# Context attention of a fused two-layer block: first round turned four token tiles at a time, second scores by block-diagonal keys, one bias addition moved

### What is the reference?

```python
fused = bitnet_linear(text_embeddings, W_txt, b_txt)
inv_sqrt_e = 1.0 / math.sqrt(e)
for Wa, ba in ((W_att0, b_att0), (W_att1, b_att1)):
    kv = bitnet_linear(image_embeds, Wa, ba)
    k = jnp.concatenate([kv, kv], axis=-1)
    scores = jnp.einsum('bse,bpe->bsp', fused, k) * inv_sqrt_e
    attn = jax.nn.softmax(scores, axis=-1)
    fused = fused + 0.1 * jnp.einsum('bsp,bpe->bse', attn, k)
avg_img = jnp.mean(image_embeds, axis=1, keepdims=True)
concatenated = jnp.concatenate([fused, jnp.broadcast_to(avg_img, (b, s, e))], axis=-1)
h = jax.nn.relu(bitnet_linear(concatenated, W_f1, b_f1))
return bitnet_linear(h, W_f2, b_f2)      # the caller: x = x + tanh(g_xattn[1]) * this
```

### Which lines change?

The attention of round 0 of a half (four tiles of 32 columns, 128 together) goes to a tile of its own, `at0`, and is turned by a single transpose; ScalarE evicts 128 columns for a half and not 512. The scores product then takes the 128 rows (tile, context row) against a 128x128 matrix `k01` that holds the small matrix four times on its diagonal: one product for a half, not four. To build it, `kA4` holds the keys of round 0 four times side by side (a copy on VectorE, in `second_context(1)`), `keys01` writes the small matrix on four groups of partitions, and VectorE multiplies it by a mask of the blocks (`vmask`). Since the second turn still wants both attentions side by side, VectorE copies `at0` into `at`. The bias addition to `xs` now stands ahead of the second half of `fused`. The new tiles lie in `oT` and `qT`.

```diff
@@ -173,7 +173,10 @@
         cq2 = sb("cq2", [P, B, 2, M], F16)
         visT, imgT = sb("visT", [P, B * M]), sb("imgT", [P, B * M])
         kA, kR = sb("kA", [P, 2, B * M]), sb("kR", [2 * M, B, P])
-        k01 = sb("k01", [M, B, M])
+        k01 = oT[:, 0:B * P].rearrange("p (b n) -> p b n", b=B)
+        at0T = qT[:, 0:B * P]
+        at0 = qT[:, B * P:2 * B * P].rearrange("p (t m) -> p t m", m=M)
+        kA4 = oT[:, B * P:2 * B * P].rearrange("p (b t m) -> p b t m", b=B, m=M)
         avg, a16, aq = sb("avg", [P, B]), sb("a16", [P, B], F16), sb("aq", [P, B], F16)
         amh = sb("amh", [P, 3])
         t16, tq = sb("t16", [P, B * N], F16), sb("tq", [P, B * N], F16)
@@ -531,9 +534,10 @@
                         evac(sc1[:, b * HT:(b + 1) * HT], score_pairs(b)[:, :, 1]).then_inc(s["sc1_ready"], 1)
                 for b in range(B):
                     act.wait_ge(s["atT_psum"], B * r + b + 1)
-
-                    nc.scalar.activation(half(atT[0:M * (r + 1)], b), bank[2 + b][0:M * (r + 1), :], ACT.Copy,
-                                         scale=(1.0, 0.1)[r]).then_inc(s["atT_ready"], 1)
+                    if r == 0:
+                        evac(at0T[:, b * P:(b + 1) * P], bank[2 + b][:, 0:P]).then_inc(s["atT_ready"], 1)
+                    else:
+                        nc.scalar.activation(half(atT, b), bank[2 + b][0:2 * M, :], ACT.Copy, scale=0.1).then_inc(s["atT_ready"], 1)
             act.wait_ge(s["cat_inv"], 1)
             nc.scalar.activation(half(t16, 1), bank[5][:], ACT.Identity, scale=inv[:, 4:5],
                                  bias=C("round")).then_inc(s["cat16_ready"], 1)
@@ -881,8 +885,7 @@
             def keys01():
                 pe.wait_ge(s["kv1_ready"], 2)
                 for b in range(B):
-                    mm = nc.tensor.matmul(bank[7][0:M, b * M:(b + 1) * M], kA[:, 0, b * M:(b + 1) * M], kA[:, 1, b * M:(b + 1) * M],
-                                          start=True, stop=True)
+                    mm = nc.tensor.matmul(bank[7][:, b * M:(b + 1) * M], kA4[:, b].rearrange("p t m -> p (t m)"), kA[:, 1, b * M:(b + 1) * M], start=True, stop=True)
                 mm.then_inc(s["kv1_psum"], 1)
 
             def to_tokens(j):
@@ -945,15 +948,12 @@
             pe.wait_ge(s["kv1_ready"], 3)
             for b in range(B):
                 pe.wait_ge(s["attn_ready"], b + 1)
-                for j in range(HT):
-                    mm = nc.tensor.transpose(bank[2 + b][0:M, j * P:(j + 1) * P], at[:, b * HT + j, 0, :], ident)
-                mm.then_inc(s["atT_psum"], 1)
+                nc.tensor.transpose(bank[2 + b][:, 0:P], at0[:, b * HT:(b + 1) * HT, :].rearrange("p t m -> p (t m)"),
+                                    ident).then_inc(s["atT_psum"], 1)
             keep_clock(2, 4)
             for b in range(B):
                 pe.wait_ge(s["atT_ready"], b + 1)
-                for j in range(HT):
-                    mm = nc.tensor.matmul(bank[6 + b][:, j * M:(j + 1) * M], tok(half(atT[0:M], b), j), k01[:, b, :], start=True, stop=True)
-                mm.then_inc(s["sc_psum"], 1)
+                nc.tensor.matmul(bank[6 + b][:, 0:P], tok(at0T, b), k01[:, b, :], start=True, stop=True).then_inc(s["sc_psum"], 1)
 
             for b in range(B):
                 nc.tensor.matmul(bank[4 + b][:], ident, half(fT, b), start=True, stop=False)
@@ -1340,6 +1340,8 @@
                 dve.wait_ge(s["y_psum"], t + 1)
                 v.tensor_tensor(xg[:, t, :], bank[2 + t % 2][:, 0:D], w1t[:, t, HID:HID + D], ALU.add).then_inc(s["y_ready"], 1)
 
+            k4_done = []
+
             def second_context(part):
 
                 dve.wait_ge(s["ctx_q"], 3)
@@ -1351,10 +1353,13 @@
                         last = v.tensor_scalar(kA[:, r, :], bank[7][:, r * B * M:(r + 1) * B * M], dq[:, 3 + r:4 + r], L(f"b_att{r}"),
                                                ALU.mult, ALU.add)
                     last.then_inc(s["kv1_ready"], 1)
+                    dve.wait_ge(s["kv1_ready"], 1)
+                    k4_done.append(mark(v.tensor_copy(kA4, kA[:, 0, :].rearrange("p (b m) -> p b m", b=B).unsqueeze(2).broadcast_to([P, B, HT, M]))))
                 if part in (2, 3):
                     r = part - 2
                     rows = slice(r * M, (r + 1) * M)
                     dve.wait_ge(s["kv1_psum"], 2)
+                    dve.wait_ge(s["dve_chain"], k4_done[0])
                     for b in range(B):
                         o = (B * r + b) * P
                         last = v.scalar_tensor_tensor(out=kR[rows, b, :], in0=bank[7][rows, o:o + P], scalar=dq[rows, 3 + r:4 + r],
@@ -1363,8 +1368,11 @@
                         last.then_inc(s["kv1_ready"], 1)
                 if part == 4:
                     dve.wait_ge(s["kv1_psum"], 3)
-                    v.tensor_scalar(k01[:], bank[7][0:M, 0:B * M].rearrange("p (b m) -> p b m", b=B), 0.1, None,
-                                    ALU.mult).then_inc(s["kv1_ready"], 1)
+                    for b in range(B):
+                        last = v.scalar_tensor_tensor(out=k01[:, b, :].rearrange("p (t m) -> p t m", m=M),
+                                                      in0=bank[7][:, b * M:(b + 1) * M].unsqueeze(1).broadcast_to([P, HT, M]), scalar=0.1,
+                                                      in1=spread(C("vmask")[:, HC * DH:VW], M), op0=ALU.mult, op1=ALU.mult)
+                    last.then_inc(s["kv1_ready"], 1)
 
             def large_ternary(n):
 
@@ -1456,6 +1464,8 @@
             code(half(tq, 0), half(t16, 0)).then_inc(s["text_q"], 1)
             dve.wait_ge(s["dve_chain"], t16_done)
             code(half(tq, 1), half(t16, 1)).then_inc(s["text_q"], 1)
+            v.scalar_tensor_tensor(out=xs[:], in0=L("r_f2").unsqueeze(1).broadcast_to([P, T, D]), scalar=tg[:, GX1:GX1 + 1],
+                                   in1=xs[:], op0=ALU.mult, op1=ALU.add).then_inc(s["f2_biased"], 1)
             dve.wait_ge(s["text_psum"], B)
             dve.wait_ge(s["text_ready"], 1)
             v.tensor_scalar(half(fT, 1), bank[5][:], dq[:, 2:3], L("b_txt"), ALU.mult, ALU.add).then_inc(s["text_ready"], 1)
@@ -1492,9 +1502,8 @@
                     return v.reciprocal(srd[:, half_tiles], ssum[:, half_tiles])
 
                 if r == 1:
-
-                    v.scalar_tensor_tensor(out=xs[:], in0=L("r_f2").unsqueeze(1).broadcast_to([P, T, D]), scalar=tg[:, GX1:GX1 + 1],
-                                           in1=xs[:], op0=ALU.mult, op1=ALU.add).then_inc(s["f2_biased"], 1)
+                    dve.wait_ge(s["attn_ready"], B)
+                    copied = mark(v.tensor_copy(at[:, :, 0], at0))
                     shared = each_half(first_rounds_share)
                 found = each_half(largest)
                 for b in range(B):
@@ -1504,7 +1513,9 @@
                 inverted = each_half(inverses)
                 for b in range(B):
                     chained(inverted, b)
-                    v.tensor_tensor(at[:, tiles(b), r], sex[:, tiles(b)], spread(srd[:, tiles(b)], M), ALU.mult).then_inc(s["attn_ready"], 1)
+                    if r == 1:
+                        dve.wait_ge(s["dve_chain"], copied)
+                    v.tensor_tensor(at0[:, tiles(b)] if r == 0 else at[:, tiles(b), 1], sex[:, tiles(b)], spread(srd[:, tiles(b)], M), ALU.mult).then_inc(s["attn_ready"], 1)
 
             for b in range(B):
                 dve.wait_ge(s["fused_psum"], b + 1)
```

### Where does the old version spend its time?

One profiled execution on the slowest core, in us unless ns is written; L12 is line 12 of the kernel. 1 busy time (PEld: TensorE's weight loads), 2 busy tenths in 40 slices (PEclk: granted clock), 3 DMA queues, 4 the chain that ended last, 5 costly groups with the idle time before them and its releaser, 6 DMA issues.

```text
span 172.8 us, 3324 instructions
## 1 busy us (share of the span) xinstructions
PE 159.9 (93%) x1039; PEld 111.4 (64%) x1039; DVE 130.9 (76%) x449; ACT 86.2 (50%) x214; POOL 64.9 (38%) x73
## 2 busy tenths in 40 slices
PE   7999999999999989999999897999998968789994
PEld 5864578849575989999999433663324525246763
DVE  0485487897987669979571995754898998999991
ACT  2025868759556334434330085132199735876831
POOL 0223564100400677777770340000000135899730
PEclk9999999999999999999999999999999999999999
DMA  5999800000020887776614000000000000000112
GB/s 156 375 376 335 231 1 2 2 4 0 17 105 4 232 232 196 212 228 174 205 46 140 0 0 2 0 4 0 0 2 0 4 0 0 2 0 0 30 30 61
DMA packets 8656, 14.71 MB, mean 85 GB/s; under 512 B 944, under 2 KB 4144, under 8 KB 8512
## 3 DMA queue, kind: packets, MB, share of 16 engines
q1 hardware_dynamic: 7696, 12.45, 22.9%
q0 software_dynamic: 800, 1.64, 3.6%
q10 hardware_dynamic: 144, 0.43, 0.9%
HBM read 12.15 MB, written 2.36 MB: 84 GB/s over the span
## 4 chain that ended last, share of the span: by engine, by line
PE 47%; DVE 31%; issue 7%; ACT 6%; POOL 4%; DMA 3%; DVEq 0%; POOLq 0%; ACTq 0%
PE bank L675 5%; PE bank L845 5%; PE bank L658 5%; PE bank L729 4%; PE bank L856 4%; POOL y_tokens L339 3%; PE bank L705 3%; DVE hmax L1532 2%; PE bank L756 2%; PE bank L747 2%; DVE bank L1154 2%; PE bank L719 2%; DVE w L1720 2%; PE bank L829 2%; DMA h1T<-y_tokens 2%
## 5 line engine op out<-in xcount | busy, mean ns | idle before, releaser
L658 PE MATMUL bank<-ph 128*128 128x512 f16 x157 | 40.1, 379 | 1.3 <-DVE xs L1435 0.9
L309 POOL TENSOR_TENSOR rs<-ve,mhalf 128x4 f32<-128x4 f32 x8 | 8.3, 1034 | 61.4 <-DVE ve L1578 34.4
L658 PEld LDWEIGHTS bank<-ph 128*128 128x128 f16 x157 | 14.8, 100 | 15.4 <-DVE xs L1435 1.9
L326 POOL DMA_INDIRECT xg<-x_tokens,idx x13 | 13.6, 1045 | 14.1 <-DVE idx L1306 10.5
L856 PE MATMUL bank<-w,hT 128*128 x120 | 16.0, 276 | 0.6 <-ACT hT L501 0.6
L845 PE MATMUL bank<-xgT,w1t 128*128 128x128 f32 x120 | 16.2, 278 | 0.0
L856 PEld LDWEIGHTS bank<-w,hT 128*128 128x128 f32 x120 | 14.6, 192 | 0.9 <-issue 0.8
L845 PEld LDWEIGHTS bank<-xgT,w1t 128*128 128x128 f32 x120 | 14.6, 192 | 0.1
L339 POOL DMA_INDIRECT y_tokens<-xg,tok_of x12 | 12.5, 1044 | 3.7 <-issue 3.4
L393 ACT ACTIVATE xgT<-bank 128x128 f32<-128x128 f32 x15 | 4.2, 277 | 18.7 <-PE bank L837 15.9
L1335 DVE TENSOR_SCALAR hT<-bank,w1t 128x128 f32<-128x128 f32 x30 | 9.1, 345 | 5.3 <-PE bank L845 5.3
(11 more groups left out here) (293 smaller groups left out, 365.1 us busy)
## 6 DMA issues: line engine op xcount, KB each, us to landing
w1t<-in_moe_w1x SPq DMA_DIRECT2D x15, 322.0 KB
pl<-in_pk_l SPq DMA_DIRECT2D x1, 1284.5 KB, 9.2
pf<-in_pk_f SPq DMA_DIRECT2D x1, 560.0 KB, 10.1
xs<-in_x SPq DMA_DIRECT2D x2, 256.0 KB, 4.7
y_tokens<-blank SPq DMA_DIRECT2D x1, 512.0 KB, 11.2
x_tokens<-xn SPq DMA_DIRECT2D x2, 256.0 KB, 2.0
h1T<-y_tokens SPq DMA_DIRECT2D x2, 256.0 KB, 2.9
pa<-in_pk_a ACTq DMA_DIRECT2D x1, 420.0 KB, 3.9
```

Source lines behind the costliest of these rows:

```text
L309: nc.gpsimd.tensor_tensor(rs[:, b * HT:(b + 1) * HT], ve[:, b * HT:(b + 1) * HT], mhalf[:], ALU.pow).then_inc(s["rstd_ready"], 1)
L326: nc.gpsimd.indirect_dma_start(out=xg[:, t, :], out_offset=None, in_=x_tokens, in_offset=bass.IndirectOffsetOnAxis(ap=idx[:, t:t + 1], axi ...
L658: nc.tensor.matmul(bank[k][:].rearrange("p (a b) -> p a b", b=P), HF("ones"), HF("ones").unsqueeze(1).broadcast_to([P, 4, P]), start=True, ...
```

### What were the times without the change?

| | |
|---|---|
| device time, median of 3 runs | 174.64 us |
| the profiled execution: its time, its span | 174.99 us, 172.8 us |
| TensorE busy (1,039 matmuls) | 159.9 us, 93% |
| VectorE busy | 130.9 us, 76% |
| ScalarE, GpSimd busy | 86.2 us, 64.9 us |
| chain that ended last: PE, DVE, issue, ACT | 47%, 31%, 7%, 6% |
| granted TensorE clock | 1.00 of full speed |

### What was predicted before the run?

Between the two attention rounds the kernel was taken as bound by latency, in one chain of waits. 174.64 - 2.0 (turn and products) + 0.05 (bias addition) = 172.7 us, between 172.1 and 173.7.

### Faster or slower?

The kernel now needs 1.3% less time.

The changed kernel took 172.49 us (median of 20 runs, 171.55 to 174.71), the kernel before 174.62 us in the same series (20 runs, 173.72 to 177.03). The ratio is 0.987, with a 95% interval of 0.984 to 0.990, so the kernel became 1.0 to 1.6% faster. The forecast was 172.7 us. Medians here are over all runs, while the ratios leave out executions that were disturbed, so the quotient of two medians can differ from the ratio.

A forecast was written before the change was run, and what follows sets the result against it.

The forecast's parts named there:

- That the stretch is bound by latency and hands its gain on whole: Between the two attention rounds: one chain of waits ending at 115.27 us; all behind is one dependent chain and moves along.
- The turn with narrow evictions, beside the two fillers: 0.9 us until the product: Round 0 to 1: transposes start at 111.91, both halves turned by about 112.3, two evictions and two fillers end by about 112.8.
- Four matmuls for sixteen, 0.5 us for 1.97 us: Score share: four matmuls of 128 columns, 0.13 us apart, take about 0.5 us, ending near 113.3, 2.0 us earlier than 115.27.
- 0.05 us for the moved bias addition: Ahead of the second half of `fused`: 1.28 us into a 1.17 us gap costs 0.1 us, counted 0.05 as TensorE is busy.
- Nothing for the copy and the masks in the expert loop: Expert loop: under 1 us more on VectorE, counted as nothing, since the loop's end waited 1.67 us for rows from DRAM.
- The other side: Strongest opposite case: VectorE's extra steps delay the experts' results by 1 us, the moved addition round 0 by 1.28 us: 174.9 us.

### Why the prediction came out right

The main cause of the measured 2.1 us (174.62 to 172.49 us): the step from the finished softmax of the first round to the finished share of the second scores, which everything behind it waits for, became 1.98 us shorter, because it issues six fewer transposes, evicts a quarter of the columns and issues twelve fewer product matmuls. The stretch around it, from the text product to the second round's transposes, measured 11.04 us before and 9.05 us after, and 9.05 us again in a second execution; the part behind it was equal to 0.03 us. About 0.7 us come from the turn and 1.3 us from the products.

- **That the stretch is bound by latency and hands its gain on whole.** Right. TensorE counts as busy 93% of the time before, but fillers are part of that; VectorE waited for the products, and everything behind moved along (55.28 and 55.25 us).
- **The turn with narrow evictions, beside the two fillers: 0.9 us until the product.** Right in kind, 0.2 us too long. The product started 0.71 us behind the first transpose, where it had been 1.39 us. The two evictions took 0.27 and 0.28 us, as priced, but 0.45 us together, as the second began before the first had ended; and the first half's product started before the second half's eviction was done. With the turn's cost put back alone (four transposes and 512 evicted columns a half) the stretch grew by 0.91 us and the time was 173.84 us.
- **Four matmuls for sixteen, 0.5 us for 1.97 us.** Right in kind, 0.17 us too short: they took 0.67 us. The 0.13 us for one was the length of eight transposes (1.03 us) divided by eight; four of them are three such steps and the full 0.28 us of the last. So the products ended 1.38 us behind the first transpose, where 1.4 us were forecast, because a turn sized 0.2 us too long and products sized 0.17 us too short cancelled: the saving of 2.0 us is right by its mechanism, and this close by luck. With the score share cut into four products a half again, the stretch grew by 1.26 us. This is the larger part of the gain. A pass of 32 columns and one of 128 cost nearly the same here: sixteen of 32 columns took 1.93 us and four of 128 columns 0.67 us; with the 0.28 us of the last one taken off, that is a step of 0.11 us and of 0.13 us. What the sixteen matmuls have in common in both kernels is sixteen weight loads of 128 columns, which filled 1.86 of the 1.93 us. The weight loads fit as the pace of these products, but that isn't shown, as no run varied the loads under the same products. The Trainium skill, page "TensorE: Matmul & The Clock Gate", section "LDWEIGHTS (loading the stationary operand)", has the load time set by the columns P, about P/1.2 ns, and not by the rows; for 128 columns that is an estimate of 107 ns. On the rows the traces agree: in the kernel before the weights had 32 rows, in the kernel with four products a half 128 rows, and sixteen matmuls took 1.97 and 1.93 us. On the columns they agree in direction only: a load of 32 columns for the transposes lasted 0.096 us (the kernel before) and one of 128 columns 0.14 us (the turn's cost put back), which is 1.5 times and not four times as long, and the eight transposes took 1.03 and 1.06 us, so there the load didn't set the pace. So the change filled rows of the array that had stood empty, and paid nothing for them.
- **0.05 us for the moved bias addition.** It cost nothing that shows: the second half of `fused` started 0.89 us behind the first, against 0.88 us, and moved alone in the kernel before, the addition gave a ratio of 0.9994 and a stretch of 11.03 us against 11.04 us. The price was drawn from 1.28 us against a gap of 1.17 us, but the addition started at 107.56 us while the row ahead of it ran to 107.64, and the next one started at 108.81 before the addition's end at 108.84. Overlaps of that size also fit the opposite test: put back between the rounds of the changed kernel, the addition made the stretch 0.27 us longer and not the 0.4 to 0.5 us expected. It still shows what the move is for: it isn't worth anything alone, but without it the change would have brought about 1.7 us and not 2.0 us, as the faster share no longer leaves a gap of 1.28 us.
- **Nothing for the copy and the masks in the expert loop.** Nothing speaks against it. VectorE's busy time ahead of the stretch was 0.4 us more (78.53 against 78.11 us), and GpSimd's last scatter was no later (89.10 us against 89.50 us). Both are readings of single executions, and no run took the copy and the masks out, so a cost of some tenths of a microsecond can't be told from the spread ahead of the stretch.
- **The other side.** The forecast named 174.9 us, if VectorE's extra steps in the loop and the addition both cost their full length. Neither cost anything that shows.

The stretch's 1.99 us repeats to 0.01 us; the 0.14 us by which the gain of the medians (2.13 us) exceeds it is not explained and is within their spread. The whole times of the kernels with one part put back were higher than the stretches say: 1.3 us over the changed kernel for the turn (stretch 0.91 us) and 1.8 us for the products (stretch 1.26 us). That both parts count, and which is the larger, rests on the stretches; the rest of these times stays open.

### What carries over to other kernels?

Where a small product sits in a dependent chain, count its matmuls before its columns (here, in f32, one of 32 columns and one of 128 followed the last after 0.11 and 0.13 us): four tiles of 32 rows each can go through one full transpose and one product against a block-diagonal matrix that is built earlier, in a stretch that has room. When a wait gets shorter, look at what was hidden in it, and move that out at the same time; here the move measured as nothing alone and was still worth 0.27 us of the gain. Compare such kernels by the stretch between two events that both have: in one execution of the changed code, with only the bias addition back between the rounds, the stretch was 1.7 us shorter than in the kernel before, but the last scatter took 2.1 us longer to land and the part behind the stretch 0.5 us longer, so that the span was 173.6 us against 172.8 us.

### What did the runs show that was not expected?

- The time from the issue of the last scatter to DRAM until it had landed was 2.25 us or 3.74 us in two executions of one kernel, and up to 4.34 us in another kernel of the series, with the work ahead of it alike. It is on the chain, so a single execution moves by 1.5 to 2.1 us, about what the change is worth. Why it varies isn't shown.
- ScalarE's eviction from PSUM took 1.08 us for two of 512 columns and 0.45 us for two of 128: four times the columns cost 2.4 times as much (a single one lasted 0.59 and 0.27 us; the second begins before the first has ended). The number of partitions, 32 or 128, made no difference to the wide one (1.06 and 1.08 us for two).
- The granted clock can fall behind such a wait. In the profiled execution of the changed kernel with the score share cut into four products a half again, TensorE stood idle for 2.73 us ahead of the fillers behind the expert loop; from 101 to 104 us of the span the granted clock was 0.50, the 1.2 GHz level, and sixteen fillers, which were on the chain, took 5.31 us. With only the bias addition back between the rounds TensorE stood idle for 2.81 us at the same place, the clock stayed at 1.00, and sixteen fillers took 3.80 us (2.33 and 1.47 us). So one idle time of this length was followed by a loss of 1.5 us and another by none; why isn't shown. The two timelines, with the clock's line from the page of the first between them (40 slices of the span, in tenths):

```profile
99.85 5.31 PE L662 MATMUL bank<-ph 128*128 128x512 f16 x16 [2.73 <-DVE xs L1445]
...
PEclk9999999999999999999999969999999999999999
...
100.11 2.33 PE L662 MATMUL bank<-ph 128*128 128x512 f16 x10 [2.81 <-DVE xs L1443]
...
102.59 1.47 PE L662 MATMUL bank<-ph 128*128 128x512 f16 x6 [0.15 <-DVE xs L1443]
```
